# Two norms shared by two engines, and the first constants loaded in parts, in a fused transformer kernel

## The diff under test

VectorE and ScalarE each scale two of the four tiles in both norms. In the first, ScalarE also scales and shifts one of the two transposed halves. Constants and modulation weights come in two parts: identity, biases, conditioning and the first norm's weights ahead of the query and key weights, the rest after them. VectorE works out the second norm's gains later. ScalarE makes the selection matrices after its part of the norm, once all four transfers of `w_rest` are in. GpSimd issues its first load of MLP weights once `w_first` is in.

```diff
-CO_FIRST = CO["sel"][1]
+CO_NORM, CO_FIRST = CO["cond"][1], CO["sel"][1]
@@ SyncE
-            sp.dma_start(co[:, 0:CO_FIRST], dr["co"][:, 0:CO_FIRST]).then_inc(s["consts"], 16)
-            sp.dma_start(cw, dr["cw"]).then_inc(s["cw_loaded"], 16)
+            sp.dma_start(co[:, 0:CO_NORM], dr["co"][:, 0:CO_NORM]).then_inc(s["consts"], 16)
+            sp.dma_start(cw[:, 0:2 * ND, :], dr["cw"][:, 0:2 * ND, :]).then_inc(s["consts"], 16)
             first_cols = WA["wv"][0]
             sp.dma_start(wa[:, 0:first_cols], dr["wa"][:, 0:first_cols]).then_inc(s["w_first"], 16)
+            sp.dma_start(co[:, CO_NORM:CO_FIRST], dr["co"][:, CO_NORM:CO_FIRST]).then_inc(s["w_rest"], 16)
+            sp.dma_start(cw[:, 2 * ND:4 * ND, :], dr["cw"][:, 2 * ND:4 * ND, :]).then_inc(s["w_rest"], 16)
             sp.dma_start(wa[:, first_cols:], dr["wa"][:, first_cols:]).then_inc(s["w_rest"], 16)
             sp.dma_start(co[:, CO_FIRST:], dr["co"][:, CO_FIRST:]).then_inc(s["w_rest"], 16)
@@ GpSimd
             inverse(0, msn, inv)
             pool.memset(va[:, :, :, :], 1.0).then_inc(s["setup_pool"], 1)
+            pool.wait_ge(s["w_first"], 16)
             for n in range(3):
@@ ScalarE
+            def scaled(norm, src, out, inverse):
+                act.wait_ge(s["norm_steps"], 3 * norm + 2)
+                for k in range(2, NT):
+                    act.activation(out[:, k, :], src[:, k, :], ACT.Copy, scale=inverse[:, k:k + 1]).then_inc(s["hn_act"], 1)
...
             squares_of(0, x1, hn_a, ms)
-            act.wait_ge(s["consts"], 16)
+            scaled(0, x1, hn_a, inv)
+            act.wait_ge(s["norm_steps"], 3)
+            act.wait_ge(s["hTa_ps"], ND)
+            act.activation(hT_a[:, 1, :], bank(5), ACT.Identity, scale=gb[:, 1:2], bias=gb[:, 3:4]).then_inc(s["hTa_ready"], 1)
+            act.wait_ge(s["w_rest"], 64)
             for strip in range(4):
                 act.activation(sel[:, strip, :, :], sel_raw, ACT.Copy, scale=const("strips")[:, strip:strip + 1])\
                     .then_inc(s["sel_ready"], 1)
...
             squares_of(1, xm, hn_b, ms_b)
+            scaled(1, xm, hn_b, inv_b)
@@ TensorE
-            def transposes(src, base, ready, each, per, done=0):
+            def transposes(src, base, ready, each, done=0, second_half=None):
 
                 for k in range(NT):
-                    pe.wait_ge(s[each], done + k // per + 1)
+                    if second_half is None:
+                        pe.wait_ge(s[each], k // 2 + 1)
+                    else:
+                        pe.wait_ge(s[(each, second_half)[k // 2]], done + k % 2 + 1)
...
                 for k in range(ND):
-                    pe.wait_ge(s["hTa_ready"], k + 1)
+                    pe.wait_ge(s["hTa_ready"], ND)
...
-            pe.wait_ge(s["consts"], 16)
-            transposes(hn_a, 4, "hTa_ps", "hn", 1)
+            pe.wait_ge(s["consts"], 32)
+            transposes(hn_a, 4, "hTa_ps", "hn", 0, "hn_act")
...
-            transposes(hn_b, 0, "hTb_ps", "hn", 1, NT)
+            transposes(hn_b, 0, "hTb_ps", "hn", 2, "hn_act")
@@ VectorE
             def scaled(norm, src, out, inverse):
-                dve.wait_ge(s["inverses"], 2 * norm + 2)
-                for k in range(NT):
+                dve.wait_ge(s["norm_steps"], 3 * norm + 2)
+                for k in range(NT // 2):
                     dve.tensor_scalar(out[:, k, :], src[:, k, :], inverse[:, k:k + 1], None, ALU.mult)\
                         .then_inc(s["hn"], 1)
...
-            dve.wait_ge(s["consts"], 16)
-            dve.wait_ge(s["cw_loaded"], 16)
-            link(dve.tensor_tensor(cw_cond, cw, const("cond")[:, None, :].to_broadcast([P, 4 * ND, COND]), ALU.mult))
             scaled(0, x1, hn_a, inv)
-            link(dve.tensor_reduce(gb, cw_cond, AX, ALU.add))
-            link(dve.tensor_tensor(gb, gb, const("cb"), ALU.add))
-            for d in range(ND):
-                scale_shift("a", 4, 0, hT_a, d)
+
+            def gains(cols):
+
+                link(dve.tensor_tensor(cw_cond[:, cols, :], cw[:, cols, :],
+                                       const("cond")[:, None, :].to_broadcast([P, 2 * ND, COND]), ALU.mult))
+                link(dve.tensor_reduce(gb[:, cols], cw_cond[:, cols, :], AX, ALU.add))
+                return dve.tensor_tensor(gb[:, cols], gb[:, cols], const("cb")[:, cols], ALU.add)
+
+            dve.wait_ge(s["consts"], 32)
+            gains(slice(0, 2 * ND)).then_inc(s["norm_steps"], 1)
+            dve.wait_ge(s["norm_steps"], 3)
+            scale_shift("a", 4, 0, hT_a, 0)
+            dve.wait_ge(s["w_rest"], 64)
+            link(gains(slice(2 * ND, 4 * ND)))
             zeros(slice(ZEROED, NPAIR))
```

More of the change, by code:

```diff
@@ L207, in phase_dense @@
         s = {n: ctx.enter_context(nc.semaphore(n)) for n in (
-            "x_loaded", "consts", "cw_loaded", "w_first", "w_rest", "raw_loaded", "zeros", "wb_loaded", "setup_pool", "sel_ready", "spread_ps",
-            "link", "squares", "inverses", "hn", "hTa_ps", "hTa_ready", "qk_ps", "hi_ready", "lo_ready",
+            "x_loaded", "consts", "w_first", "w_rest", "raw_loaded", "zeros", "wb_loaded", "setup_pool", "sel_ready", "spread_ps",
+            "link", "squares", "norm_steps", "hn", "hn_act", "hTa_ps", "hTa_ready", "qk_ps", "hi_ready", "lo_ready",
             "sel_ps", "stack_ready", "v_ps", "va_ready", "s_ps", "smax", "m_ps", "mrow_ready", "mrow_back",
@@ L288, in inverse @@
             def inverse(norm, mean_eps, out):
-                pool.wait_ge(s["inverses"], 2 * norm + 1)
-                pool.tensor_tensor(out, mean_eps, half, ALU.pow).then_inc(s["inverses"], 1)
+                pool.wait_ge(s["norm_steps"], 3 * norm + 1)
+                pool.tensor_tensor(out, mean_eps, half, ALU.pow).then_inc(s["norm_steps"], 1)
             inverse(0, msn, inv)
             pool.memset(va[:, :, :, :], 1.0).then_inc(s["setup_pool"], 1)
+            pool.wait_ge(s["w_first"], 16)
             for n in range(3):
@@ L390, in heads_out @@
                 if g % 2 == 0:
-                    act.wait_ge(s["w_rest"], 32)
+                    act.wait_ge(s["w_rest"], 64)
                     act.activation(heads_t[:, g // 2, :], bank(6), ACT.Copy, scale=const("odd")[:, 0:1])\
@@ L549, in values_a @@
                 if k == 0:
-                    pe.wait_ge(s["w_rest"], 32)
+                    pe.wait_ge(s["w_rest"], 64)
                 if k == 2:
@@ L858, in _ @@
             down(NM - 1)
-            transposes(xc, 0, "yT_ps", "xc_ready", 2)
+            transposes(xc, 0, "yT_ps", "xc_ready")
             pe.wait_ge(s["xc_ready"], 2)
@@ L920, in _ @@
             local_to_output()
-            transposes(x1, 4, "x1T_ps", "x1_ready", 2)
+            transposes(x1, 4, "x1T_ps", "x1_ready")
             keep_warm(5, 3)
@@ L959, in odd_out @@
             def odd_out(g):
-                dve.wait_ge(s["w_rest"], 32)
+                dve.wait_ge(s["w_rest"], 64)
                 dve.wait_ge(s["osb_ready"], g + 1)
@@ L1115, in squares_of @@
                 dve.wait_ge(s["squares"], 2 * (norm + 1))
-                dve.tensor_scalar(mean_eps, mean, 1e-6, None, ALU.add).then_inc(s["inverses"], 1)
+                dve.tensor_scalar(mean_eps, mean, 1e-6, None, ALU.add).then_inc(s["norm_steps"], 1)
             zeros(slice(0, ZEROED))
```

## The program it belongs to

```python
g = (t @ gw.T + gb)[:, None, :]            # t: 64 conditioning values of the sequence
b = (t @ bw.T + bb)[:, None, :]
inv_rms = lax.rsqrt(mean(x * x, axis=-1, keepdims=True) + 1e-6)
norm = g * x * inv_rms + b
# h = x + attention(norm1(x)), 16 heads of 16, softmax over 512 tokens
# h = h + swiglu(norm2(h)), 1024 hidden
# x = x + local_and_linear_attention(h)
# x = x + routed_attention(rotation(x))     # top 256 queries and 128 keys in each of 4 groups
```

## Where the time went without the edit

| | us |
|---|---|
| time, median of 3 runs | 318.27 (317.31 to 318.51) |
| profiled execution, own time | 318.99 |
| profiled span, slowest core | 317.2 |
| TensorE busy | 295.5 (93%) |
| VectorE busy | 193.8 (61%) |
| ScalarE busy | 169.2 (53%) |
| GpSimd busy | 117.0 (37%) |
| first norm: VectorE scales four tiles (from 8.41) | 1.74 |
| first norm: VectorE multiplies and reduces the modulation weights | 0.69 + 0.67 |
| first norm: VectorE scales and shifts two halves (from 10.99) | 1.53 |
| first projections, granted clock from 12.0 to 15.5 us | 0.51 |

### One profiled run, no edit

One profiled execution on the slowest core, in us unless ns is written; L12 is line 12 of the kernel. 1 busy time (PEld: TensorE's weight loads), 2 busy tenths in 40 slices (PEclk: granted clock), 3 DMA queues, 4 the chain that ended last, 5 costly groups with the idle time before them and its releaser, 6 DMA issues. The chain is left out here.

```text
span 317.2 us, 5164 instructions; the slowest of 8 cores (311.6 to 317.2 us)
## 1 busy us (share of the span) xinstructions
PE 295.5 (93%) x1897; PEld 229.9 (72%) x1897; DVE 193.8 (61%) x460; ACT 169.2 (53%) x425; POOL 117.0 (37%) x79
## 2 busy tenths in 40 slices
PE   7699969998999999998999999698999999999994
PEld 5357745453557688887978887397897997898873
DVE  4649956877484663354587017928589357547552
ACT  3257756777871232223856225256984596484920
POOL 7253859000000240000264009144269659756200
PEclk9799968999999998899999999899999999999999
DMA  7963030000000940000000006514000000000002
GB/s 173 326 192 132 11 125 2 0 3 0 3 0 3 307 165 2 0 0 3 0 0 2 2 0 207 193 31 146 23 4 1 2 0 2 0 2 1 2 0 66
DMA packets 5288, 16.91 MB, mean 53 GB/s; under 512 B 512, under 2 KB 1920, under 8 KB 4880
## 3 DMA queue, kind: packets, MB, share of 16 engines
q1 hardware_dynamic: 4832, 13.45, 14.0%
q0 software_dynamic: 432, 3.15, 2.7%
HBM read 16.04 MB, written 0.52 MB: 52 GB/s over the span
## 5 line engine op out<-in xcount | busy, mean ns | idle before, releaser
L957 DVE TENSOR_REDUCE mtok<-ps 128x1 f32<-128x512 f32 x64 | 40.8, 685 | 12.7 <-PE ps L566 12.1
L382 ACT ACTIVATE p_t<-ps 128x512 f32<-128x512 f32 x64 | 34.3, 603 | 15.3 <-PE ps L592 15.2
L592 PE MATMUL ps<-stack_q,stack_k 128*128 128x512 f32 x64 | 26.1, 451 | 3.1 <-DMA stack_q<-mrow 2.8
L1460 ACT ACTIVATE p<-ps,fneg 128x129 f32<-128x129 f32 x64 | 22.6, 377 | 7.2 <-DVE fneg L1903 7.1
L566 PE MATMUL ps<-stack_k,stack_q 128*128 128x512 f32 x64 | 25.7, 434 | 0.6 <-DVE mtok L957 0.3
L592 PEld LDWEIGHTS ps<-stack_q,stack_k 128*128 128x128 f32 x64 | 12.5, 202 | 15.1 <-ACT p_t L382 9.9
L1383 POOL TENSOR_TENSOR p<-p,frec 128x1032 f32<-128x1032 f32 x7 | 13.4, 1911 | 26.6 <-DVE frec L1911 26.6
L1372 POOL TENSOR_TENSOR w_lo<-raw_second,w_hi 128x1024 fp32r<-128x1024 f32 x6 | 14.4, 2407 | 12.2 <-ACT w_hi L1408 12.2
L1853 DVE SCALAR_TENSOR_TENSOR not_after<-ps,logits,mask_b 128x512 bf16<-128x512 f32 (+3 forms) x32 | 15.5, 544 | 4.8 <-PE ps L1560 4.8
L1589 PE MATMUL ps<-xg_hi,w_hi 128*128 128x256 f32 (+1 forms) x64 | 18.2, 285 | 0.1
L1589 PE MATMUL ps<-xg_hi,w_lo 128*128 128x256 f32 (+1 forms) x64 | 17.7, 277 | 0.0
(11 more groups left out here) (309 smaller groups left out, 887.6 us busy)
## 6 DMA issues: line engine op xcount, KB each, us to landing
mlp_raw<-in_wm POOLq DMA_DIRECT2D x3, 1024.0 KB, 5.1
raw_first<-in_ws SPq DMA_DIRECT2D x6, 512.0 KB, 5.0
raw_second<-in_ws SPq DMA_DIRECT2D x6, 512.0 KB, 4.2
wall<-in_wc SPq DMA_DIRECT2D x1, 2120.0 KB, 12.1
wa<-in_wa SPq DMA_DIRECT2D x2, 512.0 KB, 8.9
wb_raw<-in_wb SPq DMA_DIRECT2D x1, 896.0 KB, 13.4
x<-in_x SPq DMA_DIRECT2D x1, 512.0 KB, 4.2
out<-x SPq DMA_DIRECT2D x4, 128.0 KB, 2.5
```

What stands on the lines that cost most here:

```text
L382: act.activation(p_t[:, step % 2, j, :], bank(later_bank(u)), ACT.Exp, scale=0.25)\
L592: pe.matmul(bank(later_bank(u)), stack_k[:, h // 2, kt * P:(kt + 1) * P], stack_q[:, h, :], start=True, stop=True).then_inc(s["st_ps"], 1)
L957: dve.tensor_reduce(mtok[:, c, column:column + 1], bank(u % 3), AX, ALU.max).then_inc(s["smax"], 1)
L1460: act.activation(p[:, u // 2, h, :], bank(2 * (u % 2) + a // 2)[:, (a % 2) * S1:(a % 2 + 1) * S1], ACT.Exp, bias=fneg[:, c:c + 1], accum_o ...
```

## Timing with the edit

New time over old: 0.9936, so faster.

| | before | after |
|---|---|---|
| time, median of 20 runs, us | 318.25 (317.31 to 319.13) | 316.76 (313.8 to 333.3) |
| ratio, 95% interval | | 0.9936 (0.9916 to 0.9956) |
| profiled execution, own time | 318.99 | 318.51 |
| profiled span of the slowest core | 317.2 | 316.7 |

The change makes the kernel 0.64% faster, about 2.0 us.

The account below looks back on a forecast made before the run. The prediction took a chain of waits before attention, and the second norm, to bound the kernel where the change acts: 318.3 - 1.2 (first selection) - 0.4 (second norm) = 316.7 us, range 315.3 to 318.2.

Parts of the forecast that it names:

- 1.2 us earlier: Start of attention: the first selection starts at about 17.6 us instead of 18.82, a gain of 1.2 us.
- 0.4 us at the second norm: Second norm: VectorE's 1.14 us of scaling is halved, partly under the transposes, giving 0.4 us.
- the foretold 17.6: Start of attention: last constants at 12.9, then 2.56 us of matrices, two high parts of 0.60, a low part of 0.69.
- the projections 1.8 us earlier: After the first norm: scaling, modulation weights and scale-and-shift shrink, so projections start at about 10.1 us instead of 11.95.
- counted at 0.87 us: First norm: VectorE scales two tiles instead of four, so 1.74 us becomes about 0.87.
- the last constants at 12.9 us: Before the selection matrices: the last constants land 9.7 us after their issue at 3.17, so ScalarE waits until about 12.9.
- ScalarE, not TensorE, sets this: First selection: its start at about 17.6 us is set by ScalarE, so TensorE's clock there matters little.
- keep their half clock: First projections: they go on running at half clock after the change.
- the attention behind moves along: Behind the first selection: the attention moves earlier with it, by the 1.2 us gained there.
- The way to the other side: Start: last constants land 3 us later than 12.9, first selection held until after 20, about 319.9 us; slower by over 0.5%: 0.08.

## Afterwards

### Why the time came out as predicted, and which steps did not

The prediction was 316.7 us; the median is 316.76, and faster was the forecast side. It was a sum of two gains: a first selection (the first product of the attention's start) 1.2 us earlier, and 0.4 us at the second norm. That the number is met is luck in good part: the first gain was put together from steps of which several missed in opposite directions, the second was hardly there, and what the latest cores gained came in part from something that the sum didn't hold.

**The main cause.** The time is that of the slowest core, and in seven of the nine profiled kernels that is a core whose input landed late. On such cores the change makes the whole start earlier, by two parts that are both needed: the input lands earlier, with a transfer of 100 KB instead of 358.5 KB right behind it, and two engines take the norm, so the projections start earlier after it. With a collision of transfers (described below) removed on both sides, the kernel before took 315.53 us and the changed one 314.05; the first selection of the latest core started at 22.50 and at 20.29. With the load still held, the changed kernel took 315.98 us when VectorE did the whole norm again, and 315.52 with the first constants in one transfer again. Either part taken away loses the gain (the interval with one transfer, 0.9899 to 0.995, just overlaps that of the changed kernel, 0.9853 to 0.9905; no single execution does). The two losses, 1.93 and 1.47 us (0.63% and 0.46% by the ratios), add up to more than the 1.48 us of both, so they are not to be summed: in the new order VectorE's four tiles start under GpSimd's memset (2.79 us), where the kernel before multiplied the modulation weights meanwhile.

**The rest of the gain** hangs on that collision. The earlier start is worth 0.41% with the collision removed, of 0.64% in all. Without GpSimd's new wait for the weights the changed kernel kept 0.21% (317.23 us), though the same wait put into the kernel before gained nothing (ratio 0.9997). How the gain is shared between start and collision in the kernel as it stands is thus not settled to better than this.

**Missed: the core that was read.** The prediction took its starts from the slowest core of the profile before. Its input had landed early, at 4.95 us, and what made it the slowest came later: the collision, and a clock of 0.83 from 115 to 126 us that no other kernel's profiled execution shows. On the four cores with early input the first selection came at 18.8 us in the mean before and 18.5 after; on the four with late input at 20.9 and 20.2. No core had its first selection at the foretold 17.6: they lie between 18.05 and 21.19.

**Missed: the projections 1.8 us earlier.** From the input's landing they start 0.54 us earlier (7.19 to 6.65, mean of eight cores). VectorE's two tiles were counted at 0.87 us, half of the 1.74 of four, and took 2.13 on every core, since they waited for the end of GpSimd's memset of the value tiles, which starts at the same moment. (The 1.74 held some of that wait too: where the memset was over, four tiles took 1.14 us.) With the memset moved away the two took 0.62 us and the projections started 5.04 us after the landing. The Trainium skill has this in SBUF — State Buffer, "SBUF: two separate sides": GpSimd and some VectorE operations share a pair of ports that one of them holds for a whole instruction, and "the other fully blocks". The trace agrees: the first tile takes 1.88 us and ends just after the memset, the second takes 0.33 us.

**Missed: the landing of the input.** No term stood for it. Its latest core got it at 6.85, 7.16, 7.41 and 7.31 us in the four profiled kernels with 358.5 KB right behind it, and at 6.66, 5.78, 6.47, 5.75 and 5.70 in the five with 100 KB. This is one of the two parts of the cause, and it happened to make good much of what the memset took.

**Missed by a size: the last constants at 12.9 us.** ScalarE started the selection matrices at 13.46 to 14.66 us, 13.90 in the mean. The wait for them is there as foretold: on a core with the clock at full speed the first selection came 7.14 us after the projections' start and 4.50 after the matrices' (4.7 were counted), where the kernel before needs 5.17 from the projections' start on such a core (one with the third load held). On cores at half clock the projections hide most of it. So "ScalarE, not TensorE, sets this" holds on some cores only; on the slowest core after, ScalarE was waiting for TensorE again (0.96 us) when the matrices were done. Nor did the first projections keep their half clock everywhere, as was foretold: they took 5.4 us at full clock on two of the eight cores after, 6.9 to 8.2 on the others.

**Missed: 0.4 us at the second norm.** From the inverse to the first high part it was 2.61 us and is 2.54. Scaling went from 1.14 to 0.61 us, but the transposes take 1.06 us themselves and had run beside it all along.

**Missed: "the attention behind moves along".** It does so only where GpSimd's third load of MLP weights keeps clear of two row copies of 4 KB. Where it doesn't, TensorE's rows come up to 1.7 us later and the granted clock in the 8 us that follow is 0.79 on most of these cores and 0.57 on the worst, instead of 1.00; the way to the second norm takes 80.9 to 83.2 us instead of 79.0. Holding that load until the rows are back takes the kernel before to 315.53 us from 318.08, and the changed kernel from a ratio of 0.9936 to 0.9879. In the profiled executions the change cut the cores that collide from seven to two, which looked like its whole cause and isn't: with nobody colliding the change is still worth 1.48 us.

**The way to the other side** was put on the last constants landing 3 us late. They were late by 1 us.

The collision also goes with the spread from run to run. Of the changed kernel's executions but for the two longest, the eight in which no core's mean clock was below 0.977 took 313.8 to 316.36 us, the seven with a core at 0.972 or less 317.17 to 319.35. That these low clocks are the collision is an inference from the kernels with the load held, which show none below 0.977; the traces show the collision itself in one execution of each kernel.

### What to carry to other kernels

When all cores run one program and the slowest counts, read the timeline of every core, and compare from the landing of the input: a stall that goes away on six cores is worth little if the latest core keeps its own. The count of stalled cores in one profiled execution doesn't speak for the median: the kernel before with GpSimd's wait had two, in an execution of 315.77 us, and a median of 317.83. Before you count on a shorter VectorE step, look at what GpSimd does in the same microseconds, and put its memsets elsewhere. A short copy that TensorE waits for should not meet a bulk load of another queue; one wait on the load, whose data the MLP's products don't use before 116 us, gave the kernel before 2.55 us, more than the whole change.

### What the runs showed of the hardware

- 512 KB of input landed on the latest core 0.2 to 1.7 us later with a transfer of 358.5 KB right behind it in its queue than with one of 100 KB (6.85 to 7.41 against 5.70 to 6.66 us, one execution of each of nine kernels). Two of these kernels differ in little but this transfer: 7.31 and 5.78. About half of the cores of an execution show it, the others have their input at 4.2 to 5.3 us either way.
- Two 4 KB row copies, used 4.28 us after the start of the row's write when alone, took 4.76 to 6.19 us when a 1 MB load from GpSimd's queue was issued between 1.17 us ahead of them and 0.75 us behind them (15 cores). With the load 0.98 us or more behind them nothing was lost. The Trainium skill's DMA: Bandwidth & Descriptors, "Queues, rings and completion order", says that each engine takes turns between queues, a whole packet at a time. The delay fits that, though no run here looks inside the packets.
- On 13 of the 15 cores with the longer row wait the granted clock from 42 to 50 us was then 0.57 to 0.79, so TensorE ran at its lower level, 1.2 GHz, for some 3.4 to 6.9 of these 8 us (an estimate from the two figures); after the shorter one (1.07 to 1.12 us of idle time) it stayed at 2.4 GHz on every core from 40 to 56 us.
